# Attention with first-half denominators from ScalarE's sums over kept masked scores, in place of products with ones

## The chip, the core and the metric

The kernel runs on one core of a Trainium2 chip. The metric is the device time of one execution in microseconds (us), lower is better; of several runs the median is taken. A profiled execution gives the trace. Engines: PE (TensorE, its weight loads apart as PEld), DVE (VectorE), ACT (ScalarE), POOL (GpSimd), SP (SyncE, which issues the DMAs).

## What is computed

Input `x` is 4 x 1024 x 512, the context `ctx` as large. A layer norm of `x` gives the queries' input, the context the keys and values. Causal attention over 16 heads of 32 follows, an output projection, a residual, a second layer norm and a mixture of experts in which each group of 32 tokens sends one token to each of 128 expert sets. The part that the change touches:

```python
qh = (q @ Wq.T).reshape(Bq, Sq, N_HEADS, hd).transpose(0, 2, 1, 3)
kh = (k @ Wk.T).reshape(Bq, Sq, N_HEADS, hd).transpose(0, 2, 1, 3)
vh = (v @ Wv.T + bv).reshape(Bq, Sq, N_HEADS, hd).transpose(0, 2, 1, 3)
scores = jnp.einsum('bhsd,bhtd->bhst', qh, kh) * scale
mask = jnp.triu(jnp.ones((Sq, Sq), dtype=bool), k=0).at[0, 0].set(False)
scores = jnp.where(mask, -jnp.inf, scores)
probs = jax.nn.softmax(scores, axis=-1)
out = jnp.einsum('bhst,bhtd->bhsd', probs, vh)
```

## The kernel before

The program has three stages: projections in 8 chunks of 512 tokens, attention in 16 rounds, then the router and the experts. The change lies in the attention.

**A round** is one of 4 batches times one of 4 groups of 4 heads. Scores are made twice. First, for the row maxima, with the queries on the partitions: PE makes 48 products a round (`chunk`, L1729), and DVE takes the maximum of each over its columns (`maximum`, L1499 where a mask is added in the same pass, L1502 where none is). The first 16 of them (`FIRST`, `EARLY`) are the four query blocks of the first half, four heads each, 128 to 512 columns wide; their maxima go to `mx_e`. The other 32 belong to the second half, queries 512 to 1023. The 16 maxima are transposed by PE (`turn`, L1739), negated by ACT (`negate`, L1616) and put by a DMA as one more row below the queries, so that the second product gives scores with the maximum taken off.

Second, with the keys on the partitions: 12 steps (`STEPS`), 4 for the first half (key blocks 0, 3, 1, 2 with 512, 128, 384 and 256 queries), 8 for the second. For each step and head PE makes a product (`score`, L1749), ACT writes its exponential to `p_t` (`exponential`, L1638; narrow heads share a bank and an instruction), POOL clears what the mask forbids in diagonal blocks (`mask`, L1366, L1370), and PE multiplies with the values into bank 6 (`values`, L1768) and with a column of ones into bank 7 (`sums`, L1788), which gives the denominators, over the 32 partitions of a head. In the second half POOL adds up the exponentials of five steps (`join`, L1385), so that `sums` runs for 4 of 8 steps only. In the first half DVE adds step 3 to the last 256 columns of step 2 (`pair_up`, L1480), and `sums` runs for 512, 128, 128 and 256 columns. The last round has no joins and no pair.

At the end of a half ACT copies outputs and denominators (`take`, L1623, L1625), DVE inverts the denominators between two 32-block transposes (`invert`, L1464 to L1470), POOL multiplies (`divide`, L1392) and SP stores.

**Order.** The steps go in six groups of two (`GROUPS`). In group g PE first runs `full_width`: the products for the next round's maxima, as many as `SHARE[g]` says, mixed with the scores of group g + 1; then the values and sums of group g. All these products take turns in six banks (`RINGS`): one waits until what stood in its bank six products earlier is read, a score by ACT, a product for the maxima by DVE (`reuse`). DVE, ACT and POOL each follow their own fixed order: in group 1 DVE inverts the previous round's second half and adds the pair ahead of its maxima, in group 3 it inverts the first half.

Of the kernel before, what the change touches and what calls it, by code (L numbers as in the profile page):

```python
# [15 lines left out]
HG = 4  # L16
# [919 lines left out]
def project_attend_route(nc, a, m, keep):  # L936
# [26 lines left out]
    NC = len(CHUNKS)  # L963
    TRIED = [sum(c[3] for c in CHUNKS[:n] if c[4]) for n in range(NC + 1)]
# [10 lines left out]
    FIRST_SUM = {0: 0, 1: min(k for k in range(BASE, NS) if k not in JOINED or k == LAST)}  # L975

    INVERSIONS = {1: 1, 3: 0}
    PAIR = (2, 3)
    PAIR_AT = 1
    TURN_SLOT = 2  # L980

# [26 lines left out]
    with ExitStack() as ctx:  # L1008
# [18 lines left out]
        mx_e = sb("mx_e", [P, HG * ST // 2], F32)  # L1027
        mx_ab = sb("mx_ab", [P, 2, HG * ST // 2], F32)
# [57 lines left out]
        p_pair = put("p_pair", [P, HG, SPAN[PAIR[1]][1]], F32, tried_at)  # L1086
# [54 lines left out]
        paired = sem("paired")  # L1141
# [97 lines left out]
        with nc.Block() as block:  # L1239
            @block.sync  # L1240
            def _(sp):
# [77 lines left out]
                for it in range(NIT):  # L1319
# [7 lines left out]
                    if it + 2 < NIT:  # L1327
# [13 lines left out]
                store(NIT - 1, 0)  # L1341
# [5 lines left out]
            def _(pool):  # L1347
# [38 lines left out]

                def divide(it, half):
                    pool.wait_ge(spread, it * 2 + half + 1)
                    pool.wait_ge(o_read, (it * 2 + half) * 2 + 2)
                    if it > 0:  # L1390
                        pool.wait_ge(o_stored[half], it * 16)
                    pool.tensor_tensor(o_n[:, half], o_sb[:, half], r_sb[:, half], ALU.mult).then_inc(divided, 1)  # L1392
# [17 lines left out]
            def _(dve):  # L1410
# [562 lines left out]
```

## Time and profile before

| | |
|---|---|
| three runs, median (lowest to highest) | 1137.85 us (1135.37 to 1138.74) |
| the profiled execution | 1145.62 us, span 1143.8 us |
| busy over the span | PE 1092.8, DVE 879.0, ACT 600.0, POOL 527.9 us |
| granted clock, mean | 0.989 |

The span runs from the first to the last instruction of the profiled execution, whose own time is 1.8 us longer. Busy times say how much each engine had to do, not what the end waited for: that is in the chain of waits, which is followed back from the end.

### The profile page before, as it was taken

How to read it: one execution, taken by the hardware profiler on the slowest of the kernel's cores; microseconds unless marked ns; L12 is line 12 of the kernel's file. 1: busy time of each engine (PE TensorE's matmuls, PEld its weight loads, DVE VectorE, ACT ScalarE, POOL GpSimd, SP SyncE). 2: the span in 40 equal slices, each digit the busy share in tenths (PEclk: the TensorE clock that was granted, in tenths of full speed). 3: DMA queues.
4: the chain of work that ended last, by engine and by line, in shares of the span. 5: the costliest groups of instructions: out<-in, count | busy, mean ns of one | idle time of the engine just before them, and what ended most of it. 6: DMA issues, size and time to landing. Idle time of an engine off the chain costs nothing.

```text
span 1143.8 us, 27720 instructions
## 1 busy us (share of the span) xinstructions
PE 1092.8 (96%) x10784; PEld 762.2 (67%) x10784; DVE 879.0 (77%) x2229; ACT 600.0 (52%) x1100; POOL 527.9 (46%) x330
## 2 busy tenths in 40 slices
PE   7999999999899999999999999999999997888797
PEld 5788788888565556556656555565688886775454
DVE  6756766676588888888888888886588886668677
ACT  4222223222566666666666666677444435456675
POOL 1000000010478888887788887876466550000234
PEclk9999999999899999999999999999999999998999
DMA  8878896769745566665555566622499886652867
GB/s 290 302 261 280 307 351 231 246 235 295 193 99 119 117 135 149 149 148 112 117 120 118 130 148 149 149 78 75 156 329 301 288 292 201 199 167 58 271 193 251
DMA packets 167616, 223.35 MB, mean 195 GB/s; under 512 B 10688, under 2 KB 95168, under 8 KB 167488
## 3 DMA queue, kind: packets, MB, share of 16 engines
q1 hardware_dynamic: 167488, 221.62, 66.3%
q8 instruction: 84, 1.38, 0.5%
q14 instruction: 44, 0.36, 0.1%
HBM read 143.69 MB, written 77.63 MB: 193 GB/s over the span
## 4 chain that ended last, share of the span: by engine, by line
PE 80%; DVE 9%; DMA 4%; issue 4%; ACT 1%; SPq 1%; DVEq 0%; POOL 0%; ACTq 0%
PE p_bank L1729 12%; PE p_bank L1749 11%; PE p_bank L1768 10%; PE p_bank L1812 7%; PE p_bank L1813 7%; PE p_bank L1814 7%; PE p_bank L868 4%; PE p_bank L1788 4%; DVE tried L1499 3%; PE p_bank L390 2%; PE p_bank L353 2%; PE p_bank L351 2%; PE p_bank L844 2%; PE p_bank L352 2%; PE p_bank L880 2%
## 5 line engine op out<-in xcount | busy, mean ns | idle before, releaser
L1638 ACT ACTIVATE p_t<-p_bank 128x512 f32<-128x512 f32 (+1 forms) x608 | 305.8, 586 | 131.5 <-PE p_bank L1749 129.6
L1499 DVE CUSTOM_DVE_ANT_0 tried<-p_bank,ban 128x512 bf16<-128x512 f32 (+3 forms) x512 | 228.2, 485 | 70.4 <-PE p_bank L1729 70.3
L1729 PE MATMUL p_bank<-k_stack,q_stack 96*128 96x512 f32 (+3 forms) x768 | 235.8, 367 | 1.3 <-ACT p_t L1638 0.9
L1749 PE MATMUL p_bank<-q_stack,k_stack 97*128 97x512 f32 (+3 forms) x768 | 218.0, 355 | 7.1 <-DVE mx_e L1499 4.6
L1385 POOL TENSOR_TENSOR p_sum<-p_sum,p_t 128x2048 f32<-128x2048 f32 x45 | 207.0, 4600 | 3.8 <-ACT p_t L1638 3.8
L1729 PEld LDWEIGHTS p_bank<-k_stack,q_stack 96*128 96x128 f32 x768 | 136.6, 190 | 75.4 <-issue 33.5
L1502 DVE TENSOR_REDUCE mx_ab<-p_bank 128x1 f32<-128x512 f32 x256 | 163.7, 683 | 0.0
L1749 PEld LDWEIGHTS p_bank<-q_stack,k_stack 97*128 97x128 f32 x768 | 132.7, 191 | 37.7 <-DVE mx_e L1499 13.3
L1768 PE MATMUL p_bank<-p_t,v_tile 128*32 128x512 f32 (+3 forms) x1536 | 156.2, 493 | 0.9 <-POOL p_t L1366 0.9
L1370 POOL TENSOR_SCALAR_AFFINE_SELECT p_t<-p_t 128x512 f32<-128x512 f32 x112 | 71.7, 641 | 74.3 <-ACT p_t L1638 74.3
L1353 POOL MEMSET k_stack<- 1x4096 f32 x1 | 3.5, 3517 | 219.8 <-DVE c_lo L1567 219.8
L612 POOL TENSOR_TENSOR kept_o_sum<-kept_o_sum,kept_x_in 128x512 f32<-128x512 f32 x18 | 22.9, 1284 | 169.3 <-ACT kept_o_sum L702 169.2
L759 DVE STREAM_TRANSPOSE y_rows<-kept_wide 128x1024 f32<-128x1024 f32 x64 | 73.5, 1211 | 13.6 <-PE p_bank L880 13.4
L1768 PEld LDWEIGHTS p_bank<-p_t,v_tile 128*32 128x32 f32 x1536 | 40.0, 109 | 60.0 <-issue 42.9
L1385 POOL TENSOR_TENSOR p_sum<-p_t 128x2048 f32<-128x2048 f32 x15 | 69.0, 4603 | 21.5 <-ACT p_t L1638 21.5
L696 ACT COPY kept_wide<-p_bank 128x1024 f32<-128x1024 f32 x60 | 57.3, 1023 | 25.4 <-PE p_bank L868 23.3
L1788 PE MATMUL p_bank<-p_t,ones 128*32 128x128 f32 (+3 forms) x816 | 65.3, 392 | 0.0
L1392 POOL TENSOR_TENSOR o_n<-o_sb,r_sb 128x512 f32<-128x512 f32 x32 | 53.4, 1670 | 9.4 <-DVE r_sb L1470 9.4
L1812 PE MATMUL p_bank<-c_hi,w_hi 128*128 128x512 f32 x128 | 51.6, 403 | 6.2 <-DVE wk_lo L1516 6.2
L1668 ACT CAST q_hi_s<-p_bank 128x512 fp32r<-128x512 f32 x32 | 18.8, 586 | 70.6 <-PE p_bank L1814 70.6
L1570 DVE TENSOR_TENSOR q_lo_s<-p_bank,q_hi_s 128x512 fp32r<-128x512 f32 x32 | 22.0, 690 | 43.6 <-ACT q_hi_s L1668 43.6
L351 PE MATMUL p_bank<-wo_hi,o_hi 128*128 128x512 f32 x128 | 55.3, 432 | 0.0
(139 smaller groups left out, 2084.9 us busy)
## 6 DMA issues: line engine op xcount, KB each, us to landing
q_stack<-q_hi SPq DMA_DIRECT2D x64, 256.0 KB, 6.3
k_stack<-k_hi SPq DMA_DIRECT2D x30, 512.0 KB, 9.8
x_in<-in_x SPq DMA_DIRECT2D x8, 1024.0 KB, 9.7
x_t<-in_x_t SPq DMA_DIRECT2D x8, 1024.0 KB, 9.0
k_hi<-k_hi_s SPq DMA_DIRECT2D x8, 1024.0 KB, 5.5
k_lo<-k_lo_s SPq DMA_DIRECT2D x8, 1024.0 KB, 7.5
v_rows<-v_out SPq DMA_DIRECT2D x8, 1024.0 KB, 7.8
q_hi<-q_hi_s SPq DMA_DIRECT2D x8, 1024.0 KB, 4.2
```

Of the source, the lines that this page charges most:

```text
L351: pe.matmul(bank[:, A + i % 2], oh, wo_hi[:, k], start=(k == 0), stop=False)
L1385: pool.tensor_tensor(p_sum[:, :, CH - w:CH], first, pt[:, k % SLOTS_P, :, 0:w], ALU.add).then_inc(joined, 1)
L1499: dve.tensor_tensor_reduce(scrap, got, ban0[:] if i == 0 else ban[:, CH - w:CH], 1.0, -3e38, ALU.add, ALU.max, to[:, col:col + 1]).then_in ...
L1502: dve.tensor_reduce(to[:, col:col + 1], got, AX.X, ALU.max).then_inc(mx_read, 1)
L1638: act.activation(pt[:, k % SLOTS_P, u * m:(u + 1) * m, 0:w], bank[:, RINGS["score", n][0], 0:m * w].rearrange("p (m w) -> p m w", m=m), AC ...
L1729: pe.matmul(bank[:, to, 0:w], qs[it % SLOTS][0:R, i * P // CH, h, i * P % CH:i * P % CH + P], ks[it % SLOTS][0:R, h, t0:t0 + w], start=Tru ...
L1749: mm = pe.matmul(bank[:, to, h % m * w:(h % m + 1) * w], ks[slot][0:R + 1, h, j * P:(j + 1) * P], qs[slot][0:R + 1, sh, h, CH - w:CH], sta ...
L1768: mm = pe.matmul(bank[h * HD:(h + 1) * HD, OB, c0:c0 + w], vt[it % SLOTS][:, j, h * HD:(h + 1) * HD], pt[:, k % SLOTS_P, h, 0:w], start=(k ...
L1788: mm = pe.matmul(bank[h * HD:(h + 1) * HD, DB, c0:c0 + w], ones[:], of, start=first_sum, stop=(k in (3, NS - 1)), tile_position=(0, h * HD ...
L1812: pe.matmul(out, lh, rh, start=(k == 0), stop=False)
L1813: pe.matmul(out, lh, rl, start=False, stop=False)
L1814: mm = pe.matmul(out, ll, rh, start=False, stop=(k == KD - 1))
```

## The change

In rounds 1 to 15 the first half's denominators are no longer products with ones. The DVE pass for the 16 early maxima adds the mask and now keeps the masked scores as float32 in `kept` (before, they went to a scrap tile as bfloat16). After the 16th, DVE rounds the maxima to float32r, as the negated row has them (`round_maxima`), and makes a column of biases. ACT then runs 16 further exponentials a round from `kept`, each with such a bias and with its row sum accumulated into `tally` (`tally_up`), at places that the table `TALLY_AFTER` gives: after which step and unit, how many. DVE inverts the 128x16 tally (`invert_tally`), POOL widens it to 32 columns a head (`widen_share`), PE transposes it into bank 7 (`spread_share`), ACT copies it (`keep_share`), and DVE multiplies the outputs, straight from their bank, with it (`multiply`) ahead of group 2's maxima. The first half's `sums`, `pair_up`, `take`, `invert` and `divide` go in these rounds; round 0 keeps them, without the pair. The pair in round 0 and its semaphore are gone, and POOL clears column 0 of a diagonal block's first key by a select.

```diff
...
+    RECIP_SLOT = 3
+    SPREAD_SLOT = 3
+    TALLY_AFTER = {(7, 3): 3, (8, 1): 1, (9, 3): 2, (10, 0): 2, (11, 1): 1, (11, 3): 2, (0, 1): 1, (0, 3): 1, (1, 0): 3}
+
+    def summed_alone(it, k):
+
+        if k < BASE:
+            return it == 0
+        return it == NIT - 1 or k not in JOINED or k == LAST
...
-        p_pair = put("p_pair", [P, HG, SPAN[PAIR[1]][1]], F32, tried_at)
+        kept = put("kept_scores", [P, KEPT_AT[EARLY]], F32, tried_at)
...
                 def store(it, half):
-                    sp.wait_ge(divided, it * 2 + half + 1)
+                    if half == 0 and it > 0:
+                        sp.wait_ge(multiplied, it)
+                    else:
+                        sp.wait_ge(divided, half_no(it, half) + 1)
                     sp.dma_start(m.o.rearrange("g p (b s) -> b g p s", b=B)[it // NG, it % NG][:, half * CH:(half + 1) * CH],
-                                 o_n[:, half]).then_inc(o_stored[half], 16)
+                                 o_sb[:, 0] if half == 0 and it == 0 else o_n[:, half]).then_inc(o_stored[half], 16)
...
+                    if it == 1:
+                        store(0, 0)
                     if it > 0:
-                        store(it - 1, 0)
                         store(it - 1, 1)
                     if it == NIT - 2:
                         sp.wait_ge(step_done, it * NS)
                         router.sync_weights(sp)
+                    if it > 0:
+                        store(it, 0)
                     if it + 1 < NIT:
                         place_row(2 * it + 2)
...
+                def widen_share(it):
+                    pool.wait_ge(share_ready, it)
+                    if it > 1:
+                        pool.wait_ge(share_turned, it - 1)
+                    pool.tensor_copy(share_wide[:].rearrange("p i h d -> p h i d"),
+                                     share[:].rearrange("p (h i) -> p h i", i=ST // 2).unsqueeze(3).broadcast_to([P, HG, ST // 2, HD])
+                                     ).then_inc(share_widened, 1)
...
-                        if k in (1, 3) and it > 0:
-                            divide(it - 1, 0 if k == 1 else 1)
-                        if k == 8 and it == NIT - 1:
-                            divide(it, 0)
+                        if k == 1 and it == 1:
+                            divide(0, 0)
+                        if k == 2 and it > 0:
+                            widen_share(it)
+                        if k == 3 and it > 0:
+                            divide(it - 1, 1)
...
-                def pair_up(it):
-
-                    wide, narrow = PAIR
-                    c0 = SPAN[narrow][0] - SPAN[wide][0]
-                    dve.wait_ge(masked, it * MASKS + max(MASK0[wide], MASK0[narrow]) + 1)
-                    if it > 0:
-                        dve.wait_ge(step_done, (it - 1) * NS + narrow + 1)
-                    dve.tensor_tensor(p_pair[:], pt[:, wide % SLOTS_P, :, c0:SPAN[wide][1]],
-                                      pt[:, narrow % SLOTS_P, :, 0:SPAN[narrow][1]], ALU.add).then_inc(paired, 1)
+                def invert_tally(it):
+                    dve.wait_ge(tallied, it * EARLY)
+                    if it > 1:
+                        dve.wait_ge(share_widened, it - 1)
+                    dve.reciprocal(share[:], tally[:]).then_inc(share_ready, 1)
+
+                def multiply(it):
+                    dve.wait_ge(share_kept, it)
+                    dve.wait_ge(step_done, it * NS + BASE)
+                    if it > 1:
+                        dve.wait_ge(o_stored[0], 16 * it)
+                    dve.tensor_tensor(o_n[:, 0], bank[:, OB], r_sb[:, 0], ALU.mult).then_inc(multiplied, 1)
+
+                def round_maxima(it):
+                    dve.wait_ge(mx_read, it * NC + EARLY)
+                    dve.wait_ge(mx_turned, 2 * it - 1)
+                    dve.tensor_copy(mx_r[:], mx_e[:]).then_inc(rounded, 1)
+                    dve.wait_ge(rounded, it)
+                    if it > 1:
+                        dve.wait_ge(tallied, (it - 1) * EARLY)
+                    dve.tensor_scalar(mx_neg[:], mx_r[:].bitcast(F32), -SCALE, None, ALU.mult).then_inc(neg_ready, 1)
...
                         scrap = tried0[:, n % 4, 0:w]
-                        if n >= 4:
+                        if c < EARLY and it > 0:
+                            scrap = kept[:, KEPT_AT[c]:KEPT_AT[c + 1]]
+                        elif n >= 4:
                             dve.wait_ge(mx_read, n - 3)
+                        if c < EARLY and it > 1:
+                            dve.wait_ge(tallied, (it - 2) * EARLY + c + 1)
...
+                    if c == EARLY - 1 and it > 0:
+                        round_maxima(it)
...
-                        if g in INVERSIONS:
-                            half = INVERSIONS[g]
-                            if it - half >= 0:
-                                invert(it - half, half)
-                        if g == PAIR_AT and it < NIT - 1:
-                            pair_up(it)
-                        for n in range(BEFORE[it, g], BEFORE[it, g] + TAKES[it][g]):
+                        if g == 1 and it > 0:
+                            invert(it - 1, 1)
+                        if g == 2 and it > 0:
+                            multiply(it)
+                        if g == 3 and it == 0:
+                            invert(0, 0)
+                        if g == 0 and it == NIT - 1:
+                            invert_tally(it)
+                        for at, n in enumerate(range(BEFORE[it, g], BEFORE[it, g] + TAKES[it][g])):
+                            if g == 0 and at == RECIP_SLOT and it > 0:
+                                invert_tally(it)
                             maximum(n)
...
+                def tally_up(it, c):
+                    h, i = CHUNKS[c][:2]
+                    col = h * (ST // 2) + i
+                    part = kept[:, KEPT_AT[c]:KEPT_AT[c + 1]]
+                    act.wait_ge(neg_ready, it)
+                    if it > 1:
+                        act.wait_ge(share_ready, it - 1)
+                    act.activation(part, part, ACT.Exp, bias=mx_neg[:, col:col + 1], scale=SCALE,
+                                   accum_out=tally[:, col:col + 1]).then_inc(tallied, 1)
+
+                def keep_share(it):
+                    act.wait_ge(share_turned, it)
+                    if it == 1:
+                        act.wait_ge(divided, 1)
+                    else:
+                        act.wait_ge(multiplied, it - 1)
+                    act.copy(r_sb[:, 0], bank[:, DB]).then_inc(share_kept, 1)
...
-                            if k == 6:
+                            if k == 6 and it == 0:
                                 take(it, 0)
+                            if k == 5 and it > 0:
+                                keep_share(it)
                             for u in range(UNITS[k]):
                                 if it > 0 or (k, 0) not in AHEAD:
                                     exponential(it, k, u)
+                                of = it if k in GROUPS[0] else it + 1
+                                if 0 < of < NIT:
+                                    for _ in range(TALLY_AFTER.get((k, u), 0)):
+                                        tally_up(of, counted[of])
+                                        counted[of] += 1
...
+                    of = mx_l[:] if late else mx_e[:] if it == 0 else mx_r[:].bitcast(F32)
+                    pe.transpose(bank[0:HG * ST // 2, to, 0:P], of, ident[:]).then_inc(mx_turned, 1)
+
+                def spread_share(it):
+                    pe.wait_ge(share_widened, it)
+                    pe.wait_ge(o_read, reads_of(it - 1, 1))
+                    for i in range(ST // 2):
+                        mm = pe.transpose(bank[:, DB, i * P:(i + 1) * P],
+                                          share_wide[:, i].rearrange("p h d -> p (h d)"), ident[:])
+                    mm.then_inc(share_turned, 1)
...
-                    elif k in (0, 4):
-                        pe.wait_ge(o_read, (it * 2 + sh) * 2)
+                    elif k == 0:
+                        pe.wait_ge(o_read, reads_of(it - 1, 1))
+                    elif k == 4 and it == 0:
+                        pe.wait_ge(o_read, reads_of(0, 0))
+                    elif k == 4:
+                        pe.wait_ge(multiplied, it)
...
-                    from_pair = k == PAIR[1] and it < NIT - 1
-                    if k == PAIR[0] and it < NIT - 1:
-                        w -= SPAN[PAIR[1]][1]
-                        pe.wait_ge(paired, it + 1)
...
+                        if g == 1 and i == SPREAD_SLOT and it > 0:
+                            spread_share(it)
...
-                            if (k == LAST or k not in JOINED) and k != PAIR[0] or it == NIT - 1:
-                                if k == PAIR[1] and it < NIT - 1:
-                                    sums(it, PAIR[0])
+                            if summed_alone(it, k):
                                 sums(it, k)
...
```

**ScalarE, steps 8 to 11 (groups 4 and 5 of the exponentials), from the scores of step 8 on.** `p_t` takes the exponentials, `o_sb` and `d_sb` the copies at a half's end. Before:

```order
L1638 ACTIVATE p_t<-p_bank 128x2x256 x2
L1638 ACTIVATE p_t<-p_bank 128x512 x4
L1638 ACTIVATE p_t<-p_bank 128x4x128
L1638 ACTIVATE p_t<-p_bank 128x512 x8
L1638 ACTIVATE p_t<-p_bank 128x4x128
```

Now:

```order
L1722 ACTIVATE p_t<-p_bank 128x2x256 x2
L1700 ACTIVATE kept_scores,tally<-kept_scores,mx_neg 128x384
L1722 ACTIVATE p_t<-p_bank 128x512 x4
L1700 ACTIVATE kept_scores,tally<-kept_scores,mx_neg 128x512 x2
L1722 ACTIVATE p_t<-p_bank 128x4x128
L1700 ACTIVATE kept_scores,tally<-kept_scores,mx_neg 128x384
L1700 ACTIVATE kept_scores,tally<-kept_scores,mx_neg 128x128
L1722 ACTIVATE p_t<-p_bank 128x512 x2
L1700 ACTIVATE kept_scores,tally<-kept_scores,mx_neg 128x128
L1722 ACTIVATE p_t<-p_bank 128x512 x2
L1700 ACTIVATE kept_scores,tally<-kept_scores,mx_neg 128x512
L1700 ACTIVATE kept_scores,tally<-kept_scores,mx_neg 128x256
```

Eight tallies of 128 to 512 columns stand between exponentials that followed one another, three of them among those of steps 10 and 11 (in the listing of before, the eight of 512 are step 11 and the next round's step 0).

**VectorE, the end of group 1 and the start of group 2.** `mx_e` holds early maxima, `mx_ab` late ones; a row without an input reads out the maximum of the row above. Before:

```order
L1499 ISA tried,mx_e<-p_bank,ban 128x256
L1499 ISA mx_e 128x1
L1499 ISA tried,mx_e<-p_bank,ban 128x128
L1499 ISA mx_e 128x1
L1499 ISA tried,mx_e<-p_bank,ban 128x256
L1499 ISA mx_e 128x1
L1499 ISA tried,mx_ab<-p_bank,ban 128x256
L1499 ISA mx_ab 128x1
L1502 TENSOR_REDUCE mx_ab<-p_bank 128x1
L1499 ISA tried,mx_ab<-p_bank,ban 128x512
```

Now:

```order
L1559 ISA kept_scores,mx_e<-p_bank,ban 128x256
L1559 ISA mx_e 128x1
L1528 TENSOR_TENSOR o_n<-p_bank,r_sb 128x512
L1559 ISA kept_scores,mx_e<-p_bank,ban 128x128
L1559 ISA mx_e 128x1
L1559 ISA kept_scores,mx_e<-p_bank,ban 128x256
L1559 ISA mx_e 128x1
L1533 CAST mx_r<-mx_e 128x16
L1537 TENSOR_SCALAR mx_neg<-mx_r 128x16
L1559 ISA tried,mx_ab<-p_bank,ban 128x256
L1559 ISA mx_ab 128x1
L1562 TENSOR_REDUCE mx_ab<-p_bank 128x1
```

The multiply stands ahead of group 2's first maximum, and the rounding and the bias ahead of its third.

**TensorE, from the middle of group 1 to its end.** Before:

```order
L1749 MATMUL p_bank<-q_stack,k_stack 128x512
L1729 MATMUL p_bank<-k_stack,q_stack 128x256
L1749 MATMUL p_bank<-q_stack,k_stack 128x512
L1729 MATMUL p_bank<-k_stack,q_stack 128x384
L1749 MATMUL p_bank<-q_stack,k_stack 128x512 x3
L1729 MATMUL p_bank<-k_stack,q_stack 128x512
L1729 MATMUL p_bank<-k_stack,q_stack 128x256
L1749 MATMUL p_bank<-q_stack,k_stack 128x512
L1768 MATMUL p_bank<-p_t,v_tile 32x384 x4
L1768 MATMUL p_bank<-p_t,v_tile 32x256 x4
L1788 MATMUL p_bank<-p_t,ones 32x128 x4
L1788 MATMUL p_bank<-p_pair,ones 32x256 x4
```

Now:

```order
L1852 MATMUL p_bank<-q_stack,k_stack 128x512
L1840 MATMUL p_bank<-ident,share_wide 128x128 x4
L1821 MATMUL p_bank<-k_stack,q_stack 128x256
L1852 MATMUL p_bank<-q_stack,k_stack 128x512
L1821 MATMUL p_bank<-k_stack,q_stack 128x384
L1852 MATMUL p_bank<-q_stack,k_stack 128x512 x3
L1821 MATMUL p_bank<-k_stack,q_stack 128x512
L1821 MATMUL p_bank<-k_stack,q_stack 128x256
L1852 MATMUL p_bank<-q_stack,k_stack 128x512
L1875 MATMUL p_bank<-p_t,v_tile 32x384 x4
L1875 MATMUL p_bank<-p_t,v_tile 32x256 x4
```

Four transposes come in among the scores, and the sums of steps 2 and 3 behind the values are gone.

## Rows read from the trace of the kernel before

**Rows 1.** Windows, one round: time, then busy (x instructions), clock, DMA.

```profile
465.00:497.60 32.60, 32.28 (x266) 19.34 (x258) 27.87 (x89) 21.83 (x44) 26.78 (x15) 1.00 0.57 131
```

**Rows 2.** Chain of waits, 437 to 503 us: start, duration, what ran.

```profile
470.40 0.65 PE p_bank L1788 x16
...
492.81 0.27 PE p_bank L1729
...
499.40 0.50 PE p_bank L1749
```

**Rows 3.** Timeline of PE: start, duration, instruction, in brackets the idle time before.

```profile
496.28 1.04 PE L1788 MATMUL p_bank<-p_t,ones 128*32 128x512 f32 x8
497.13 0.40 PE L1768 MATMUL p_bank<-p_t,v_tile 128*32 128x128 f32 x8
497.35 0.40 PE L1788 MATMUL p_bank<-p_t,ones 128*32 128x128 f32 x8
...
499.40 0.50 PE L1749 MATMUL p_bank<-q_stack,k_stack 97*128 97x512 f32 x1 [0.34 <-DVE mx_e L1499]
```

**Rows 4.** Timeline of DVE, groups 2, 3 and, a round on, 1.

```profile
471.35 0.29 DVE L1499 CUSTOM_DVE_ANT_0 tried<-p_bank,ban 128x128 bf16<-128x128 f32 x1 [1.44 <-PE p_bank L1729]
...
471.91 0.42 DVE L1499 CUSTOM_DVE_ANT_0 tried<-p_bank,ban 128x256 bf16<-128x256 f32 x1
...
475.27 0.70 DVE L1464 STREAM_TRANSPOSE d_t<-d_sb 128x512 f32<-128x512 f32 x1
...
477.00 0.25 DVE L1499 CUSTOM_DVE_ANT_0 tried<-p_bank,ban 128x128 bf16<-128x128 f32 x1
...
497.68 1.18 DVE L1480 TENSOR_TENSOR p_pair<-p_t 128x1024 f32<-128x1024 f32 x1
498.78 0.55 DVE L1499 CUSTOM_DVE_ANT_0 tried<-p_bank,ban 128x384 bf16<-128x384 f32 x1
```

**Rows 5.** Groups of DVE's instructions, whole span: busy us, mean ns, idle before.

```profile
L297 DVE TENSOR_TENSOR x<-p_bank,xb 128x512 f32<-128x512 f32 x32 | 22.0, 689 | 9.6 <-PE p_bank L353 9.4
...
L1466 DVE RECIPROCAL r_t<-d_t 128x16 f32<-128x16 f32 x32 | 8.1, 254 | 1.1
```

**Rows 6.** Timeline of PE in the router: four transposes and what follows.

```profile
818.88 0.60 PE L371 MATMUL p_bank<-ident,xn 128*128 128x128 f32 x4
819.24 0.47 PE L351 MATMUL p_bank<-wo_hi,o_hi 128*128 128x512 f32 x1
```

**Rows 7.** POOL: a group of its instructions, and a row of its timeline.

```profile
L1385 POOL TENSOR_TENSOR p_sum<-p_sum,p_t 128x2048 f32<-128x2048 f32 x45 | 207.0, 4600 | 3.8 <-ACT p_t L1638 3.8
...
495.80 0.64 POOL L1370 TENSOR_SCALAR_AFFINE_SELECT p_t<-p_t 128x512 f32<-128x512 f32 x1 [2.38 <-ACT p_t L1638]
```

**Rows 8.** Timeline of PE, groups 2 to 5.

```profile
470.98 0.50 PE L1729 MATMUL p_bank<-k_stack,q_stack 96*128 96x128 f32 x2
...
472.62 0.40 PE L1749 MATMUL p_bank<-q_stack,k_stack 97*128 97x512 f32 x1
...
478.85 0.63 PE L1749 MATMUL p_bank<-q_stack,k_stack 97*128 97x512 f32 x2
...
483.98 1.25 PE L1729 MATMUL p_bank<-k_stack,q_stack 96*128 96x512 f32 x5
...
489.78 0.68 PE L1729 MATMUL p_bank<-k_stack,q_stack 96*128 96x512 f32 x2
```

**Rows 9.** Timeline of ACT, groups 3 to 5 of PE: exponentials in one go.

```profile
477.07 3.30 ACT L1638 ACTIVATE p_t<-p_bank 128x512 f32<-128x512 f32 x6 [0.26 <-PE p_bank L1749]
482.74 2.10 ACT L1638 ACTIVATE p_t<-p_bank 128x512 f32<-128x512 f32 x4 [2.38 <-PE p_bank L1749]
...
487.93 1.57 ACT L1638 ACTIVATE p_t<-p_bank 128x512 f32<-128x512 f32 x3 [1.80 <-PE p_bank L1749]
```

**Rows 10.** Groups of ACT's instructions from SBUF to SBUF, whole span.

```profile
L230 ACT CAST o_hi<-o_raw 128x512 fp32r<-128x512 f32 x29 | 17.8, 615 | 2.1 <-DMA o_raw<-o_t 2.0
...
L244 ACT COPY kept_x<-xn 128x128 f32<-128x128 f32 x32 | 9.6, 299 | 21.2 <-DVE xn L322 21.2
```

More of the change, by code:

```diff
@@ L963, in project_attend_route @@
     NC = len(CHUNKS)
+    KEPT_AT = [sum(c[3] for c in CHUNKS[:n]) for n in range(EARLY + 1)]
     TRIED = [sum(c[3] for c in CHUNKS[:n] if c[4]) for n in range(NC + 1)]
@@ L974, in project_attend_route, with half_no, reads_of @@
     JOINED = {BASE: 0, **{k: n for n, k in enumerate(JOINS)}}
[L975 to L979, printed above, removed]
+    FIRST_SUM = min(k for k in range(BASE, NS) if k not in JOINED or k == LAST)
     TURN_SLOT = 2
+    RECIP_SLOT = 3
[5 more added lines that the diff above has]
+        return it == NIT - 1 or k not in JOINED or k == LAST
+    def half_no(it, half):
+        return it + half
+    def reads_of(it, half):
+        return 2 * half_no(it, half) + 2
     SHARE = [[2, 1, 3, 0, 0, 0, 0, 0], [1, 2, 1, 1, 1, 0, 0, 2], [2, 1, 1, 0, 1, 1, 0, 2], [2, 0, 1, 0, 1, 1, 2, 0],
@@ L1027, in project_attend_route @@
         mx_e = sb("mx_e", [P, HG * ST // 2], F32)
+        mx_r = sb("mx_r", [P, HG * ST // 2], F32R)
+        mx_neg = sb("mx_neg", [P, HG * ST // 2], F32)
+        tally = sb("tally", [P, HG * ST // 2], F32)
+        share = sb("share", [P, HG * ST // 2], F32)
+        share_wide = sb("share_wide", [P, ST // 2, HG, HD], F32)
         mx_ab = sb("mx_ab", [P, 2, HG * ST // 2], F32)
@@ L1140, in project_attend_route @@
         joined = sem("joined")
-        paired = sem("paired")
+        rounded = sem("mx_rounded")
+        neg_ready = sem("mx_neg_ready")
+        tallied = sem("tallied")
+        share_ready = sem("share_ready")
+        share_widened = sem("share_widened")
+        share_turned = sem("share_turned")
+        share_kept = sem("share_kept")
+        multiplied = sem("multiplied")
         step_done = sem("step_done")
@@ L1460, in invert @@
                 def invert(it, half):
-                    n = it * 2 + half
-                    dve.wait_ge(o_read, n * 2 + 2)
+                    n = half_no(it, half)
+                    dve.wait_ge(o_read, reads_of(it, half))
                     dve.transpose(d_t[:, half].rearrange("p b c -> p (b c)"), d_sb[:, half]).then_inc(d_turned, 1)
@@ L1619, in take @@
                 def take(it, half):
[L1620 removed]
+                    act.wait_ge(values_done, half_no(it, half) + 1)
                     if it > 0:
[L1622 removed]
+                        act.wait_ge(divided, half_no(it, half))
                     act.copy(o_sb[:, half], bank[:, OB]).then_inc(o_read, 1)
@@ L1737, in turn @@
                         pe.wait_ge(mx_read, it * NC + EARLY)
+                        if it > 0:
+                            pe.wait_ge(rounded, it)
                     to = reuse("turn", t)
-                    pe.transpose(bank[0:HG * ST // 2, to, 0:P], (mx_l if late else mx_e)[:], ident[:]).then_inc(mx_turned, 1)
+                    of = mx_l[:] if late else mx_e[:] if it == 0 else mx_r[:].bitcast(F32)
[7 more added lines that the diff above has]
+                    mm.then_inc(share_turned, 1)
                 def score(it, k, h):
@@ L1770, in values @@
                                   tile_position=(0, h * HD), skip_group_check=True)
-                    if k in JOINED and k != LAST and it < NIT - 1:
+                    if not summed_alone(it, k):
                         mm.then_inc(step_done, 1)
-                    if k in (3, NS - 1):
+                    elif k in (3, NS - 1):
                         mm.then_inc(values_done, 1)
```

24 lines of the change are left out of this document (12 added, 12 removed).

## The prediction

> **What bounds the kernel now.** I read the windows first, then the chain of waits, then the timelines of one round, the stretch from 465.0 to 497.6 us. The windows show a round of 32.6 us in which PE is busy 32.28, DVE 27.87, ACT 21.83 and POOL 26.78, at a granted clock of 1.00 [rows 1]. So PE looks like the bound, DVE stands close behind, and ACT is idle 10.8 us. The chain of waits corrects this for one stretch. From 499.40 on it runs through PE until the next round's group 0 starts at 492.81 on this scale; between 492.81 and 499.40 it runs through DVE instead (six maxima, the inversion of the denominators, the pair sum, one more maximum), and PE follows only when that maximum has freed a bank [rows 2]. A microsecond taken off PE there is worth nothing until DVE is shorter too. Everywhere else what holds PE back shows in full.
>
> A second thing to see: the six shared banks. Scores and maxima's products take them in turn, so the sixth product after a score waits for that score's exponential, and the sixth after a product for its maximum. I call the distance that is left a margin.
>
> I number places by the group of a round (two steps each, 0 to 5).
>
> **Groups 0 and 1.** Removed on PE: the sums of step 0, 496.28 to 497.13, 0.85 us; of step 1, 0.40 from 497.35 on [rows 3]; of steps 2 and 3, 0.65 [rows 2]. Removed on DVE: the pair sum, whose successor starts 1.10 after it [rows 4]. Added on DVE: the reciprocal of 16 columns, 0.25 [rows 5]. Added on PE: four 128-column transposes, 818.88 to 819.24, 0.36 [rows 6].
> - DVE's chain gets 1.10 - 0.25 = 0.85 shorter, so PE passes the point of 499.40 at 498.55. PE alone would be there 0.34 (its idle time at that point [rows 3]) and 0.85 + 0.40 earlier, at 497.81; DVE still binds, and the 1.25 of steps 0 and 1 lies under it. Were DVE's cover gone too, it would give 0.74 more.
> - Behind that point PE gains 0.65 and pays 0.36.
> - The transposes wait for POOL, which widens the reciprocals to 2048 columns between the masks of steps 2 and 3. The mask of step 2 runs from 495.80 for 0.64, on 512 columns [rows 7]. No copy of POOL is in the trace; four masks' worth of columns is 4 x 0.64 = 2.56, two-input sums of 2048 take 4.60, and from below I allow half of the first, 1.28. I take 2.56, a one-input pass like the mask. It ends at 499.00; PE comes to the transposes at about 498.9 (one product behind the point above). Wait 0.1; with 4.60 it is 2.1; with 1.28 none. The divide behind it only moves back into the idle time of POOL ahead of the mask of step 4.
>
> Sum: -0.85 - 0.65 + 0.36 + 0.1 = **-1.04 us a round**.
>
> **Group 2: DVE.** The multiply (512 columns from a bank) costs 0.69 [rows 5] and stands ahead of the group's first maximum; it can't start before the values of step 3. Before, DVE started 0.37 after the group's first product (471.35 against 470.98) [rows 4, 8]. The multiply fills that and makes the first maximum 0.4 late. Behind the second early maximum come the rounding of 16 maxima and their negative, two instructions, the second waiting for the first: by the reciprocal's 0.25 each, with overlap, 0.45. The third maximum, 471.91 to 472.33 before [rows 4], is then 0.85 late, and the score at 472.62 needs its bank [rows 8]: margin 0.3, stall 0.55, and some 0.15 more at the next bank. I take **+0.7**; from below 0.2 (the rounding hides and only the multiply counts), from above 1.1.
>
> **Group 3.** The inversion for half 0 leaves DVE (475.27 to 477.00, 1.73 us) [rows 4], which gives PE up to 0.3 there. But a tally of 384 now stands between ACT's second and third exponential; the third ended some 0.3 before the group's last score at about 479.1 needs its bank [rows 8, 9]. Together **+0.1**.
>
> **Group 4: ScalarE, the dearest place.** A tally is an exponential from SBUF to SBUF with a column of biases and an accumulated sum; the trace has none. The nearest rows are ACT's copies from SBUF: 299 ns for 128 columns, 615 for 512 [rows 10], so 0.30, 0.40, 0.51 and 0.615 for 128 to 512, and 4 x 1.83 = 7.3 us a round. From below, they overlap as exponentials do (four in 2.10 [rows 9], 0.52 apart, some 0.09 less than one's length); from above, I add 0.1 for the sum's readout. I take the copies' full lengths. In total they fit ACT's idle 10.8, less so in place. ACT did the exponentials of steps 10 and 11 in one go from 482.74. Five products follow from 483.98, 0.22 apart: the second, at 484.2, needs the second exponential (done 483.87), the third, at 484.45, needs the third (484.4), and the score behind the five, at about 485.06, the fourth (484.9) [rows 8, 9]. Now tallies of 384 and 128 (0.81) stand ahead of the second exponential and one of 128 (0.30) ahead of the fourth: 1.11 late against a margin of 0.15. **+0.95.** From below 0.7, from above 1.3.
>
> An ACTIVATE with a [128,1] column as bias costs about 93 ns more than one with an immediate, says the Trainium skill (ScalarE: Activation LUTs, section What ACT_TABLE_LOAD costs), and its 186 ns + 0.833 ns a column agrees with the copies' rows; by that rule, an estimate, five tallies on these margins cost 0.45 more a round and the time would come out near 1157 us.
>
> **Group 5.** Three exponentials from 487.93 end at 489.50; the product at 489.78 needs the third [rows 8, 9]. A tally of 384 (0.51) ahead of it: **+0.2**. The tallies at the end of the chain (after step 1) (0.40 + 0.30 + 0.40) delay ACT's read of the outputs by at most 1.1, which falls under DVE's chain of groups 0 and 1.
>
> **Moved and free.** The first-half copies of outputs and denominators leave ACT (1.2 us) and one copy of 512 comes in, with nobody waiting in time. SP's store of a half now stands behind the load of the round after next and ahead of the row of maxima, and waits for the multiply, which is over before group 2's first maxima, while that row needs group 3; I cost it nothing. DVE writes float32 instead of bfloat16 in the early maxima: free or at most 0.1.
>
> **Sum.** -1.04 + 0.7 + 0.1 + 0.95 + 0.2 = +0.9 us a round. Rounds 1 to 14 have all of it, +12.7. Round 0 has the second half alone, without the multiply (+1.2), round 15 the first alone (-1.2). **+13 us.** Against the profiled execution's 1145.62 that is 1158.6; the median of the runs, 1137.85, lies 7.8 lower, so **1151**. What a measurement can tell from no change is about 0.3%, 3.4 us.
>
> **Rivals.**
> 1. *Faster: the tallies and DVE's insertions fall into waits, the first half's gain stands.* For it: ACT idles 10.8 us a round [rows 1], and a PE that is held once has later products closer to their exponentials, so the stalls of groups 2 to 5 need not add. Against it: in group 4 the margins are 0.05 to 0.35. It decides if a tally there costs under 0.1. -1.04 x 15 = -16 us: 1122; with half of the stalls, about 1135.
> 2. *They cancel.* Lower ends everywhere (0.2, 0, 0.7, 0.1) give -0.04 a round: 1137.
> 3. *POOL's widening takes 4.60.* PE stands 2 us more for the transposes in every round, +30 on top: about 1180. For it: POOL's sums of that size take it [rows 7]. Against it: those read two tensors.
> 4. *ScalarE becomes the bound.* By the bounds from above (1.1, 0.3, 1.3, 0.35) +2.0 a round: 1166.
>
> **How the numbers follow.** Forecast 0.43 (1142 to 1160), rival 1 0.30, rival 2 0.13, rivals 3 and 4 together 0.14. So faster by over 0.3% 0.30, within 0.3% 0.13, slower 0.57. The forecast's own range is 1142 to 1160; the two signs together ask for 1124 to 1170, which leaves out the fast end of rival 1 and most of rival 3.
>
> **What would show it.** Right: PE's line of first-half sums gone; in the chain of waits PE's products of group 4 released by ScalarE's exponentials; DVE's multiply ahead of a late third maximum; a round of about 33.5 us. Wrong in the tallies: their mean length far from 0.30 to 0.62, or exponentials that still follow their scores at once. Wrong in the first half: POOL's copy far from 2.6, or PE's transposes waiting for it. The forecast falls if the round is under 32.5.

## The result and the profile after

The changed kernel takes **1261.62 us** (median of 4 runs, 1259.90 to 1263.37) against 1137.04 before (4 runs): ratio 1.110, 95% interval 1.107 to 1.112. It is slower by 124.6 us, where the prediction had +13. The profiled execution took 1261.52 us. On its page PE is busy 1140.8 us, 48 more than before, with less work in it, and the row of granted clocks, 9 nearly everywhere before, drops to 8 in many slices (a slice holds most of a round):

```profile
span 1259.7 us, 27596 instructions
...
PE 1140.8 (91%) x10364; PEld 775.0 (62%) x10364; DVE 915.3 (73%) x2229; ACT 717.1 (57%) x1565; POOL 505.2 (40%) x330
...
PEclk9999999998998899888988898889899999999889
```

The windows of one round follow, from one start of group 2's values to the next, and then pieces of it (columns as in [rows 1]: time, then busy time and instructions of PE, PEld, DVE, ACT and POOL, then the granted clock, the share of the DMA engines and GB/s):

```profile
472.21:513.09 40.88, 35.47 (x231) 20.17 (x231) 30.59 (x89) 29.59 (x75) 25.20 (x15) 0.92 0.45 105
502.44:509.80 7.36, 3.39 (x26) 1.73 (x25) 6.68 (x14) 3.44 (x8) 5.12 (x2) 0.99 1.02 215
509.80:513.09 3.29, 3.28 (x7) 2.14 (x8) 2.60 (x6) 1.68 (x3) 0.00 (x0) 0.50 1.09 222
513.09:520.09 7.00, 6.74 (x33) 2.92 (x32) 3.65 (x13) 4.98 (x15) 5.19 (x2) 0.76 0.37 116
```

A round takes 40.88 us, not 32.6. Of the 7.36 us in the second row PE works 3.39. In the third the granted clock is 0.50, the lower of PE's two levels (1.2 GHz), and it is still low for half of the fourth. The timeline of PE shows the cause of the gap as far as PE sees it, a wait of 3.98 us for DVE's late maxima, and the price of the clock: group 2's 16 products of values take 3.58 us, 1.92 before. Now, then before:

```profile
505.43 0.40 PE L1821 MATMUL p_bank<-k_stack,q_stack 96*128 96x512 f32 x1
509.81 0.79 PE L1852 MATMUL p_bank<-q_stack,k_stack 97*128 97x512 f32 x1 [3.98 <-DVE mx_ab L1559]
...
513.09 3.58 PE L1875 MATMUL p_bank<-p_t,v_tile 128*32 128x512 f32 x16
```

```profile
474.38 1.92 PE L1768 MATMUL p_bank<-p_t,v_tile 128*32 128x512 f32 x16
```

DVE in the same stretch: the multiply, two early maxima, then the rounding and the negation, in whose queue the late maxima stand:

```profile
503.85 0.69 DVE L1528 TENSOR_TENSOR o_n<-p_bank,r_sb 128x512 f32<-128x512 f32 x1 [0.61 <-issue]
...
505.13 3.70 DVE L1533 CAST mx_r<-mx_e 128x16 fp32r<-128x16 f32 x1
508.87 0.55 DVE L1537 TENSOR_SCALAR mx_neg<-mx_r 128x16 f32<-128x16 f32 x1
509.33 0.41 DVE L1559 CUSTOM_DVE_ANT_0 tried<-p_bank,ban 128x256 bf16<-128x256 f32 x1
```

Sixteen columns take 3.70 us. Their end, 508.83, is where POOL's first join ends (504.28 + 4.53 = 508.81), and the end of the negation, 509.42, where POOL's mask ends (509.40). All 15 casts of the run end within 0.05 us of the end of a join. In round 0 the cast starts late in the join (304.04 to 308.60), at 307.35, and takes 1.28 us; the negation behind it starts ahead of the mask and takes 0.17. POOL's timeline of the round above:

```profile
504.28 4.53 POOL L1418 TENSOR_TENSOR p_sum<-p_t 128x2048 f32<-128x2048 f32 x1 [1.87 <-ACT p_t L1722]
508.76 0.64 POOL L1403 TENSOR_SCALAR_AFFINE_SELECT p_t<-p_t 128x512 f32<-128x512 f32 x1
```

The groups over the whole span, for the terms of the sum:

```profile
L1533 DVE CAST mx_r<-mx_e 128x16 fp32r<-128x16 f32 x15 | 53.1, 3539 | 0.5
L1528 DVE TENSOR_TENSOR o_n<-p_bank,r_sb 128x512 f32<-128x512 f32 x15 | 10.4, 691 | 15.2 <-issue 7.9 <-PE p_bank L1875 7.2
L1424 POOL COPY share_wide<-share 128x512 f32<-128x512 f32 x15 | 9.2, 612 | 0.0
L1700 ACT ACTIVATE kept_scores<-kept_scores,mx_neg 128x512 f32<-128x512 f32 x60 | 43.6, 740 | 0.0
L1700 ACT ACTIVATE kept_scores<-kept_scores,mx_neg 128x128 f32<-128x128 f32 x60 | 24.0, 400 | 0.0
```

### The profile page after: what moved, and what is told of

Same layout as the page of the kernel before. It is cut to its first block, busy times and chain, and to the rows that moved or that the text cites. A ratio compares the mean times of both kernels' runs of the same rounds, so it can differ in the third digit from the quotient of the medians.

```text
span 1259.7 us, 27596 instructions
## 1 busy us (share of the span) xinstructions
PE 1140.8 (91%) x10364; PEld 775.0 (62%) x10364; DVE 915.3 (73%) x2229; ACT 717.1 (57%) x1565; POOL 505.2 (40%) x330
## 4 chain that ended last, share of the span: by engine, by line
PE 69%; DVE 11%; ACT 9%; issue 5%; DMA 4%; POOL 0%; DVEq 0%; ACTq 0%; SPq 0%
PE p_bank L1875 11%; PE p_bank L1852 8%; PE p_bank L1917 7%; PE p_bank L1918 7%; PE p_bank L1919 7%; PE p_bank L1821 6%; ACT p_t L1722 5%; DVE mx_r L1533 4%; PE p_bank L868 4%; ACT kept_scores L1700 3%; PE p_bank L1891 3%; DVE kept_scores L1559 2%; PE p_bank L390 2%; PE p_bank L880 2%; PE p_bank L353 2%
## 5 line engine op out<-in xcount | busy, mean ns | idle before, releaser
L1722 ACT ACTIVATE p_t<-p_bank 128x512 f32<-128x512 f32 (+1 forms) x608 | 317.8, 581 | 150.9 <-PE p_bank L1852 150.1
L1852 PE MATMUL p_bank<-q_stack,k_stack 97*128 97x512 f32 (+3 forms) x768 | 242.4, 382 | 71.3 <-DVE mx_ab L1559 56.9
L1821 PE MATMUL p_bank<-k_stack,q_stack 96*128 96x512 f32 (+3 forms) x768 | 251.7, 382 | 11.5 <-ACT p_t L1722 11.5
L1852 PEld LDWEIGHTS p_bank<-q_stack,k_stack 97*128 97x128 f32 x768 | 143.4, 201 | 119.1 <-DVE mx_ab L1559 62.5
L1559 DVE CUSTOM_DVE_ANT_0 tried<-p_bank,ban 128x256 bf16<-128x256 f32 (+3 forms) x272 | 125.9, 485 | 101.7 <-PE p_bank L1821 101.6
L1821 PEld LDWEIGHTS p_bank<-k_stack,q_stack 96*128 96x128 f32 x768 | 143.6, 198 | 89.5 <-issue 40.3
L1875 PE MATMUL p_bank<-p_t,v_tile 128*32 128x512 f32 (+3 forms) x1536 | 177.2, 560 | 0.9 <-POOL p_t L1399 0.9
L1700 ACT ACTIVATE kept_scores<-kept_scores,mx_neg 128x128 f32<-128x128 f32 (+1 forms) x240 | 133.4, 565 | 0.0
L1559 DVE CUSTOM_DVE_ANT_0 kept_scores<-p_bank,ban 128x128 f32<-128x128 f32 (+1 forms) x240 | 105.6, 482 | 34.3 <-PE p_bank L1821 32.6
L1739 ACT CAST k_hi_s<-p_bank 128x512 fp32r<-128x512 f32 x32 | 18.5, 588 | 64.4 <-PE p_bank L1919 64.4
```

The source lines that it names most:

```text
L1559: dve.tensor_tensor_reduce(scrap, got, ban0[:] if i == 0 else ban[:, CH - w:CH], 1.0, -3e38, ALU.add, ALU.max, to[:, col:col + 1]).then_in ...
L1700: act.activation(part, part, ACT.Exp, bias=mx_neg[:, col:col + 1], scale=SCALE, accum_out=tally[:, col:col + 1]).then_inc(tallied, 1)
L1722: act.activation(pt[:, k % SLOTS_P, u * m:(u + 1) * m, 0:w], bank[:, RINGS["score", n][0], 0:m * w].rearrange("p (m w) -> p m w", m=m), AC ...
L1821: pe.matmul(bank[:, to, 0:w], qs[it % SLOTS][0:R, i * P // CH, h, i * P % CH:i * P % CH + P], ks[it % SLOTS][0:R, h, t0:t0 + w], start=Tru ...
L1852: mm = pe.matmul(bank[:, to, h % m * w:(h % m + 1) * w], ks[slot][0:R + 1, h, j * P:(j + 1) * P], qs[slot][0:R + 1, sh, h, CH - w:CH], sta ...
L1875: mm = pe.matmul(bank[h * HD:(h + 1) * HD, OB, c0:c0 + w], vt[it % SLOTS][:, j, h * HD:(h + 1) * HD], pt[:, k % SLOTS_P, h, 0:w], start=(k ...
```

## The experiments

**What holds the rounding.** Theory A came from the ends that coincide: a DVE instruction from SBUF to SBUF waits until POOL's running instruction has ended. Theory B: the conversion, or the change as a whole, is slow. Four kernels on one chip.

1. The rounding as a reduce over an axis of one element, the bias column by ScalarE ahead of the tallies:

```diff
-dve.tensor_copy(mx_r[:], mx_e[:]).then_inc(rounded, 1)
...
-dve.tensor_scalar(mx_neg[:], mx_r[:].bitcast(F32), -SCALE, None, ALU.mult).then_inc(neg_ready, 1)
+dve.tensor_reduce(mx_r[:], mx_e[:].unsqueeze(2), AX.X, ALU.max).then_inc(rounded, 1)
...
+act.activation(mx_neg[:], mx_r[:].bitcast(F32), ACT.Copy, scale=-SCALE).then_inc(neg_ready, 1)
```

> Theory A (the rounding of the 16 maxima and their negation hold DVE's queue because a DVE instruction with one SBUF source and an SBUF output stands until POOL's running join has ended): with the rounding done by a reduce over an axis of one element (a reduce of 16 columns from SBUF took 188 ns beside joins before) and the bias column made by ScalarE, the rounding takes 0.2 us instead of 3.70, PE's idle time of 3.98 in front of the late maxima's product goes, the granted clock of that stretch is back at 1.00, and each of 14 rounds is about 7.5 us shorter: about 1150 us, which is what the terms of the prediction other than this one leave. Theory B (writing float32r is slow in itself, or the cast waits for something else that ends with the join): the rounding still takes 3.7 us and the time stays within 5 us of 1261.

Measured 1157.8 us, ratio 1.0154 (1.0129 to 1.0179). The reduce takes 0.17 us in the middle of a join, and PE's wait is gone. (The 188 ns that the expectation names were measured beside POOL's divide, as at 492.20 before, not beside a join.) The time is 8 us above the 1150 expected; the rest of the change costs more than forecast, as the table below shows. DVE, then POOL:

```profile
476.31 0.17 DVE L1533 TENSOR_REDUCE mx_r<-mx_e 128x16 fp32r<-128x16 f32 x1
```

```profile
475.44 4.59 POOL L1418 TENSOR_TENSOR p_sum<-p_t 128x2048 f32<-128x2048 f32 x1 [1.88 <-ACT p_t L1723]
```

2. Cast and negation kept, POOL kept idle beside them:

```diff
 def join(it, n):
+    if n == 0:
+        pool.wait_ge(neg_ready, it + 1)
```

> The cast and the negation stay as they are; POOL's first join of a round waits until both are done, so that POOL has nothing running beside them. Theory A (the cast is held by POOL's running instruction): the cast takes 0.2 us and the negation 0.2, the joins start about 1 us later, PE's wait of 3.98 us goes, and the time comes near that of the kernel with the reduce, 1150 to 1165 us. Theory B (the cast is slow in itself): it stays at 3.7 us, the joins start about 4.5 us later, and the time is 1261 us or more.

Measured 1164.6 us, ratio 1.023 (1.020 to 1.027). The same instructions on DVE, and the join behind them on POOL:

```profile
478.12 0.17 DVE L1535 CAST mx_r<-mx_e 128x16 fp32r<-128x16 f32 x1
478.33 0.17 DVE L1539 TENSOR_SCALAR mx_neg<-mx_r 128x16 f32<-128x16 f32 x1
```

```profile
478.64 4.59 POOL L1420 TENSOR_TENSOR p_sum<-p_t 128x2048 f32<-128x2048 f32 x1 [3.24 <-DVE mx_neg L1539]
```

3. `mx_r` as plain float32, nothing else:

> Leaves out the rounding of the early maxima to float32r: the same instruction copies them as plain float32. Theory A (one SBUF source, one SBUF output, POOL running): the copy still takes 3.7 us, the time stays at 1261 within 6. Theory B (the conversion to float32r is slow): the copy takes 0.2 us and the time falls towards 1150.

1261.8 us in one run. The plain copy is as slow:

```profile
L1533 DVE COPY mx_r<-mx_e 128x16 f32<-128x16 f32 x15 | 53.3, 3551 | 0.5
```

4. The kernel before plus one copy:

```diff
...
+if c == EARLY - 1 and it > 0:
+    dve.wait_ge(mx_read, it * NC + EARLY)
+    dve.tensor_copy(mx_r[:], mx_e[:]).then_inc(copied, 1)
```

> The kernel before, with nothing but one DVE copy of the 16 early maxima to an unused buffer put behind the sixteenth early maximum of rounds 1 to 15; nobody waits for the copy. Theory A: the copy stands 3 to 4 us while POOL's join runs, PE stands for the late maxima behind it and loses clock; most of the loss of the changed kernel is there with this one instruction: +60 to +110 us, 1200 to 1250. Theory B (the loss is in the many parts of the change together): +0.2 to 0.4 us a round, 1140 to 1144 us.

1208.9 us, ratio 1.062 (1.059 to 1.065): **one copy of 16 columns that nobody reads costs 71 us.** In one round, DVE, POOL and PE:

```profile
490.37 3.11 DVE L1507 COPY mx_r<-mx_e 128x16 f32<-128x16 f32 x1
```

```profile
488.89 4.55 POOL L1387 TENSOR_TENSOR p_sum<-p_t 128x2048 f32<-128x2048 f32 x1 [1.39 <-ACT p_t L1643]
```

```profile
493.86 0.50 PE L1754 MATMUL p_bank<-q_stack,k_stack 97*128 97x512 f32 x1 [2.75 <-DVE mx_ab L1501]
495.83 3.58 PE L1773 MATMUL p_bank<-p_t,v_tile 128*32 128x512 f32 x16
```

Theory A holds in all four, for copy, cast and tensor-scalar. As it was put it is too wide: in the kernel before, transposes (0.70) and reciprocals (0.25) from SBUF to SBUF stood beside a join (475.71 to 480.30) and were not held. What the Trainium skill says of it (SBUF — State Buffer, section Who interferes with whom) is that a copy, cast or tensor-scalar of DVE can run in a mode that takes the SBUF ports shared with GpSimd, that whoever is first has them for its whole instruction while the other stands, and that a tensor_reduce on trn2 never takes part; the trace agrees, with 3.70 against 0.17 us.

**Where the rest goes.** I cut a round at the first product of each group's values on PE; before, group 3's began at 479.41 and group 4's at 485.43, so that stretch is 6.02. Last column: the prediction's terms on the same stretches (of groups 0 and 1, the 0.65 of steps 2 and 3 lies between 1 and 2).

| us between values of groups | before | after | reduce | predicted | reduce - before |
|---|---|---|---|---|---|
| 0 to 1 | 6.28 | 5.65 | 5.66 | -0.39 | -0.62 |
| 1 to 2 | 5.26 | 10.65 | 5.28 | +0.05 | +0.02 |
| 2 to 3 | 5.03 | 6.96 | 5.34 | +0.10 | +0.31 |
| 3 to 4 | 6.02 | 7.23 | 7.24 | +0.95 | +1.22 |
| 4 to 5 | 5.02 | 5.44 | 5.44 | +0.20 | +0.42 |
| 5 to 0 | 4.94 | 4.95 | 4.94 | 0 | 0.00 |
| sum | 32.55 | 40.88 | 33.90 | +0.91 | +1.35 |

After and the kernel with the reduce differ in two stretches alone, by 5.37 + 1.62 = 6.99 us; in 14 rounds 98 of the 104 us between them. Some 4.05 of the 6.99 is the wait (509.81 - 502.44 = 7.37 from group 1's values to the product that waits, against 3.32 with the reduce), the other 2.9 the clock. In the stretch 3 to 4 of the changed kernel PE waits for ScalarE's exponentials:

```profile
484.61 1.29 PE L1821 MATMUL p_bank<-k_stack,q_stack 96*128 96x512 f32 x4 [0.50 <-ACT p_t L1722]
```

The other experiments but the eighth start from the kernel with the reduce. Experiments 1 to 4, 5 to 8 and 9 to 11 ran on three chips, where the kernel before took 1138.15, 1142.06 and 1140.71 us; each ratio is to that time on the same chip, and across chips the ratios and the stretches are the safer comparison.

5. The 16 tallies only at the ends of groups:

```diff
-TALLY_AFTER = {(7, 3): 3, (8, 1): 1, (9, 3): 2, (10, 0): 2, (11, 1): 1, (11, 3): 2, (0, 1): 1, (0, 3): 1, (1, 0): 3}
+TALLY_AFTER = {(7, 3): 4, (9, 3): 4, (11, 3): 5, (1, 0): 3}
```

> The kernel with the reduce for the rounding, and the 16 tallies of a round put only behind the last exponential of a group (4, 4, 5 and 3 of them), where PE multiplies values for 1.3 to 2.3 us and needs no bank. In the kernel with the reduce the stretches of groups 3, 4 and 5 are 0.31, 1.22 and 0.42 us longer than before, 1.95 a round. Theory C (tallies that stand ahead of an exponential whose bank PE needs next cost that): at least 1.3 us of it goes in each of 14 rounds, 1158 falls to 1132 to 1140. Theory D (ScalarE, busy 29.58 of 33.93 us in that kernel, is the bound as a whole): the waits only change place, and the time stays within 4 us of 1158.

1150.5 us, ratio 1.007 (1.005 to 1.009): 7 us less than the kernel with the reduce, 9 by the ratios, and neither theory. Group 3 to 4 is back at 6.03, which shows what the tallies there cost, but 4 to 5 rose to 5.90. PE now waits where four and five tallies stand in one go:

```profile
479.75 0.50 PE L1824 MATMUL p_bank<-k_stack,q_stack 96*128 96x512 f32 x1 [0.26 <-ACT m_row L1678]
...
491.97 0.73 PE L1824 MATMUL p_bank<-k_stack,q_stack 96*128 96x512 f32 x2 [0.59 <-ACT p_t L1723]
```

6. and 7. In the kernel of experiment 5, seven maxima in group 2 (`SHARE` of groups 2 and 3: a last 2 to 1, a last 0 to 1), and then 7, 7 and 9 in groups 1 to 3:

> The kernel with the tallies at the groups' ends, and one of the eight maxima of group 2 moved to group 3. Theory E (DVE's own length binds group 2: eight maxima, the multiply of 0.69 and the rounding make some 5.3 us, as long as PE's 5.28 between the values of groups 1 and 2): a maximum of 0.62 less gives 0.3 to 0.6 us a round, 4 to 9 us below the kernel with the tallies at the ends. Theory F (the group waits for something else, or group 3 pays it back): the same time within 3 us.

> As the kernel with seven maxima in group 2, and one early maximum moved on from group 1 to group 2 and one late one from group 2 to group 3, so that groups 1 to 3 have 7, 7 and 9 instead of 8, 8 and 7. PE waits 0.39 us for DVE in the second half of group 1. Theory E (DVE's length binds groups 1 and 2): another 0.2 to 0.4 us a round, 3 to 6 us. Theory F: the early maxima end later, so the rounding and the tallies behind it start later, and the time is the same or up to 5 us more.

1152.0 us (ratio 1.009, 1.006 to 1.012) and 1152.3 us (1.007, 1.004 to 1.010): no gain. In experiment 6 the stretch 1 to 2 fell by 0.23, one product of PE's (0.23), and 2 to 3 rose by 0.35. DVE's total length is not what binds group 2; theory E fell.

8. The same split in the kernel before:

> The kernel before, with nothing but one of the eight maxima of group 2 moved to group 3, for comparison. Before, DVE has no multiply in group 2 and had work for 27.87 of 32.60 us, and PE showed no wait in group 2: by theory E no gain here, 1136 to 1141 us; if it gains 4 us or more, the split of the maxima was not even before the change, and what the kernel with seven maxima gains isn't the change's.

1137.5 us, ratio 0.997 (0.995 to 0.9996): at most a small gain; the split is not used in what follows.

9. Tallies in ScalarE's gaps, the reciprocal two maxima later:

```diff
-RECIP_SLOT = 3
+RECIP_SLOT = 5
...
+TALLY_AFTER = {(7, 3): 3, (9, 3): 4, (11, 2): 1, (11, 3): 4, (1, 0): 3, (2, 1): 1}
```

> In the kernel with the tallies at the groups' ends the stretch of group 3 is back at the time of before (6.03 against 6.02), but that of group 4 is 0.88 us longer than before: there PE waits 0.59 us for the exponential behind five tallies in one go, and 0.26 us for the row of maxima behind four. Here the tallies are 3, 4, 1, 4, 3 and 1, the single ones in gaps of 0.71 and 0.39 us that ScalarE showed in front of (11,3) and behind (2,1), and the reciprocal stands two maxima later. Theory C' (a tally costs what it sticks out of ScalarE's gap at its place, and no more): group 2 to 3 loses 0.25, group 4 about 0.7, so -0.9 us a round, 1150 falls to 1136 to 1140. Theory D (ScalarE as a whole is the bound): within 4 us of 1150.

1133.5 us, ratio 0.9935 (0.9905 to 0.9965): a little better than expected: against experiment 5 the stretch 2 to 3 lost 0.52 (to 4.82) where 0.25 was expected, and 4 to 5 lost 0.73 (to 5.17). The stretch 3 to 4 is 6.07; 5 to 0 rose by 0.39 and 0 to 1 fell by 0.41. ScalarE does the same 16 tallies, so it was not the bound as a whole.

10. and 11. The multiply behind the fifth maximum of group 2, in that kernel and alone in the kernel with the reduce:

```diff
-if g == 2 and it > 0:
+if g == 2 and it == NIT - 1:
     multiply(it)
 for at, n in enumerate(...):
+    if g == 2 and at == 5 and it > 0:
+        multiply(it)
     maximum(n)
```

> As the kernel with the tallies in ScalarE's gaps, and DVE's multiply behind the fifth maximum of group 2 instead of ahead of the first (in the last round, which has none, as it was). PE's first nine products of group 2 need the banks of the first five maxima, the others need none of them before group 3. Theory G (the multiply of 0.69 ahead of the first maximum is what makes group 2 some 0.65 us longer than PE's own work): 0.3 to 0.6 us a round less than the kernel with the tallies in the gaps, 4 to 9 us, and the time comes below that of the kernel before, about 1130. Theory H: PE waits for the multiply in front of the values of step 4 instead, and the time is the same.

> The kernel with the reduce, with nothing but DVE's multiply moved behind the fifth maximum of group 2. Theory G: the stretch between the values of groups 1 and 2 falls from 5.28 by 0.3 to 0.6 us, 1158 falls to 1149 to 1154. Theory H: the same stretch with another wait, 1158 within 3.

Alone: 1152.2 us (ratio 1.012, 1.008 to 1.016), and 1 to 2 fell from 5.28 to 4.87. So the order in DVE's queue was the cause of group 2's term, not its length. Together: **1127.1 us, ratio 0.989 (0.984 to 0.993), faster than the kernel before**, and 6.4 us below experiment 9, as theory G had it. Its round, by the windows, with PE busy in nearly all of it:

```profile
458.05:489.58 31.53, 31.40 (x232) 18.77 (x231) 26.34 (x88) 29.30 (x78) 25.15 (x15) 1.00 0.59 135
```

What PE still waits for in that kernel's rounds is the DMA that brings the row of maxima, 4.6 us in 3 times; this was not followed further.

## Why the prediction was wrong

**The step that failed** is in group 2: "the rounding of 16 maxima and their negative ... by the reciprocal's 0.25 each, with overlap, 0.45". They measured 3.70 + 0.55. With POOL idle beside them (experiment 2) they take 0.17 each and 0.35 from the cast's start to that of the next maximum, so the size of the work was right; what I left out is the wait for POOL's running instruction. Of the +124.6 us some 104 are this step (1261.62 against 1157.8 with the reduce; the other 20 stand where the sum had +13): DVE's late maxima wait, PE waits for them, and then PE runs at half clock. None of the rivals named it, and both bounds (0.2 and 1.1) were set from DVE's rows alone.

Rows of the kernel before could have warned me. The reciprocal was the wrong neighbour: beside POOL's joins transposes, reciprocals and reduces from a bank ran undisturbed, but no copy, cast or tensor-scalar from SBUF to SBUF stood there. In the router one did, beside POOL's additions: of its 32 executions those with POOL idle, or ahead of POOL's instruction, took 0.55 us, and those that started while one ran ended 0.28 to 0.36 us behind its end (the longest, 1.68, behind two in a row). Two of them on DVE, then the addition on POOL that the first one met:

```profile
825.04 1.26 DVE L322 TENSOR_SCALAR xn<-x,mv,rstd 128x512 f32<-128x512 f32 x1
829.25 0.55 DVE L322 TENSOR_SCALAR xn<-x,mv,rstd 128x512 f32<-128x512 f32 x1
```

```profile
824.74 1.28 POOL L214 TENSOR_TENSOR xb<-xb,bo_row 128x512 f32<-128x512 f32 x1 [0.24 <-DMA xb<-in_x]
```

So the price stood in the trace, in another stage, and the bound from above should have been POOL's longest instruction, 4.60 [rows 7]. POOL can be the one that waits, too: its divide, 1.28 us alone, took 2.16 in the kernel before in each round in which it met DVE's pair sum (two SBUF sources, 497.68 for 1.18 [rows 4]), and 1.28 at the same place (499.33) now that the pair sum is gone:

```profile
497.84 2.16 POOL L1392 TENSOR_TENSOR o_n<-o_sb,r_sb 128x512 f32<-128x512 f32 x1 [0.43 <-DVE r_sb L1470]
```

**The other terms**, by the table, on the kernel with the reduce (1157.8):
- Groups 0 and 1: -0.62 where -0.39 was forecast for the first stretch. POOL's widening is 512 columns, as the four transposes of 128 columns in the listing of PE's order showed, not the 2048 that I read, and takes 0.61, not 2.56: rival 3 could not happen. The transposes (0.36) and the reciprocal's length (0.25) are as priced, but the instruction behind the reciprocal starts only 0.16 after it. The 0.40 for the sums of step 1 is a length; from start to start they take 0.34 (497.35 to 497.69), which changes nothing where DVE binds.
- Group 2: the multiply takes 0.69 as said, and its place ahead of the first maximum cost 0.41 (experiment 11). With rounding and negation on DVE and POOL held back (experiment 2) the stretch is 5.50, so 5.50 - 5.26 + 0.65 = 0.89 against 0.7.
- Group 4: ScalarE delays PE as forecast, +1.22 against +0.95, and experiment 5 took all of it away by moving tallies. Groups 3 and 5 were 0.2 too low each. The size that was off is the tally's: 400 ns for 128 columns and 740 for 512, where I took the copies' 299 and 615 [rows 10]. By the Trainium skill (ScalarE: Activation LUTs, section What ACT_TABLE_LOAD costs) the column of biases adds about 93 ns. The trace's tallies are 101 and 125 longer than the copies, near that, but no run separates the bias from the accumulated sum. That the estimate by that rule, 1157, comes so near 1157.8 is in part luck: groups 3 to 5 were 0.70 us a round dearer than forecast, not 0.45, and groups 0 and 1 gave 0.23 more.
- Rival 1 (the stalls fall into waits) came true only after the tallies and the multiply were placed anew: 1127 against its 1122.

## What to carry to other kernels

Before a small instruction is put into an engine's queue, ask not only how long it takes but what it shares with the engines that run beside it; look for such a pair in every stage of the trace, and where there is none, take the longest instruction of the other as the upper bound. A reduce over an axis of one element did the work of the cast without that wait (0.17 us beside a join). And where one engine's insertions stall another through a ring of banks, move each behind the last instruction whose bank is needed next: the same work in the same queues took the ratio to the kernel before from 1.015 to 0.989 (1157.8 to 1127.1 us).

## What the runs showed of the hardware

- DVE's copy, cast and tensor-scalar from SBUF to SBUF that started while an instruction of POOL ran ended with it or shortly behind, whatever was left of it (cast 3.70 of a join of 4.53, in round 0 1.28; copy 3.11 of 4.55; negation 0.55 beside a mask of 0.64; the router's tensor-scalar 0.55 to 1.68). The price is the partner's rest, not the instruction's length.
- After PE had stood 3.98 us the granted clock was at 0.50, and values took 3.58 us. In the round of experiment 4 shown, PE stood 2.75 us, the clock was 0.99 for the 1.97 us behind and 0.50 for the 3.00 us from the start of the values on. In one round each of experiments 1, 2, 5, 9 and 10, in which PE's longest wait was 0.59, it was 1.00. The clock made 2.9 of the 7.0 us a round.
- A tally's readout of the sum is an instruction of its own, 204 ns in the trace. It begins some 0.1 us before its tally ends, and the next instruction starts beside it: what followed tallies of 384 and 128 columns started 0.60 and 0.38 us after them (523.92, 524.52, 524.90), about their own lengths.
